# Four PSUM banks for scores and three for row maxima, with the maxima units halved

### What is the reference?

```python
scores = jnp.einsum('bhqd,bhkd->bhqk', q, k) / math.sqrt(hd)
scores = jnp.where(causal, scores, -jnp.inf)
att = jax.nn.softmax(scores, axis=-1)
out = jnp.einsum('bhqk,bhkd->bhqd', att, v)
out = out.transpose(0, 2, 1, 3).reshape(b, l, d)
return out @ Wo.T + bo
```

### What does the change do?

The scores get a fourth bank in the loop, the maxima of groups 2 to 7 three single banks in turn. Each unit of these maxima becomes two, one for each side. A half stands behind a score, by preference one of a head of the other side; so halves can stand behind all four scores of a step, where units stood behind the second and the fourth. The heads of a step are taken in the order 0, 1, 2, 3 instead of 0, 2, 1, 3, that is, side 0 twice and then side 1 twice, in the steps without maxima as well. Each half is reduced by an instruction of its own.

```diff
-HEAD_ORDER = (0, 2, 1, 3)
+HEAD_ORDER = (0, 1, 2, 3)
...
-RING = 3
-WIDE_RING = RING + 2
+RING = 4
+WIDE_RING = RING + 1
...
+    queue = [(g, (0, 1), *unit) for g in range(PAIRED_GROUPS) for unit in MAX_UNITS]
+    for g in range(PAIRED_GROUPS, GROUPS):
...
-                  for hh in (1, 3)]
+                  for hh in range(GH)]
...
+            while left[0] + left[1] and done * sum(room) < passed * WORK:
+                side = 1 - HEAD_ORDER[place[2]] // 2
+                if not left[side] or len(left[side]) < len(left[1 - side]) - 2:
+                    side = 1 - side
+                n = left[side].pop(0)
+                plan.setdefault(place, []).append(("max", len(queue), 0))
+                queue.append((g, (side,), *MAX_UNITS[n]))
+                done += COST[n] / 2
...
+    single, wide = itertools.cycle((3, 2, 0)), itertools.cycle((0, 2))
...
+                users += [((kind, k), (next(single if (g, s) <= (GROUPS - 2, MAX_END) else wide),))
+                          for kind, k, part in extras(g, s, hh) if kind != "o" or part == 0]
...
             n = score_place(b)
-            return bank[n][:, :] if n < RING else slot[n - RING][:, 1, :]
+            return bank[n][:, :] if n < 3 else slot[n - 3][:, 1, :]
...
                 for k, sl in enumerate(slots):
-                    for side in range(2):
+                    for side in sides:
                         rows = slice(SIDE * side, SIDE * side + QK_ROWS)
-                        last = pe.matmul(ps[:, side, k * n:(k + 1) * n], queries(g)[rows, sl, i * P:(i + 1) * P],
+                        last = pe.matmul(to[side][:, k * n:(k + 1) * n], queries(g)[rows, sl, i * P:(i + 1) * P],
...
-                dve.tensor_reduce(per_head[:, :, slots[0]:slots[-1] + 1], scores, AX.X, ALU.max
-                                  ).then_inc(S["max_free"], 1)
+                else:
+                    scores = bank_of(("max", u))[:, 0:len(slots) * n].rearrange("p (k n) -> p k n", n=n)
+                    per_head = to[:, 2 * sides[0] + slots[0]:2 * sides[0] + slots[-1] + 1]
+                dve.tensor_reduce(per_head, scores, AX.X, ALU.max).then_inc(S["max_free"], 1)
```

More of the change, by code:

```diff
@@ L18 @@
+import itertools
 from contextlib import ExitStack
@@ L268, in score_place, with max_base @@
     return b % RING if b < WIDE_FROM else (b - WIDE_FROM) % WIDE_RING
+PAIRED_GROUPS = 2
+HALVES = 2 * UNITS
+def max_base(g):
+    return UNITS * min(g, PAIRED_GROUPS) + HALVES * max(0, g - PAIRED_GROUPS)
 def max_plan():
     plan = {}
-    for g in range(2, GROUPS):
-        first = 0 if g == 2 else STEPS * (g - 2) + MAX_START
+    queue = [(g, (0, 1), *unit) for g in range(PAIRED_GROUPS) for unit in MAX_UNITS]
+    for g in range(PAIRED_GROUPS, GROUPS):
+        first = 0 if g == PAIRED_GROUPS else STEPS * (g - 2) + MAX_START
         places = [(p // STEPS, p % STEPS, hh) for p in range(first, STEPS * (g - 1) + MAX_END + 1)
-                  for hh in (1, 3)]
+                  for hh in range(GH)]
         room = [GH * step_width(s) - 2 * VECTOR_COLUMNS * ((q, s) in DIVIDE_AT or (q, s) in SPLIT_AT)
                 for q, s, _ in places]
-        n = 0
+        left = [list(range(UNITS)), list(range(UNITS))]
         done = passed = 0
@@ L284, in max_plan @@
             passed += r
[L285 to L293, removed]
+            while left[0] + left[1] and done * sum(room) < passed * WORK:
[6 more added lines that the diff above has]
+                done += COST[n] / 2
+        assert not left[0] + left[1]
+    return plan, queue
+MAX_PLAN, MAX_QUEUE = max_plan()
 def extras(g, s, hh):
@@ L326, in psum_users @@
         users += [("m", 0)] if g == 0 else [("max", u) for u in units_between(g, at, PLACES)]
-    users += [(kind, k) for g in range(GROUPS) for s in range(STEPS) for hh in range(GH)
-              for kind, k, part in extras(g, s, hh) if kind != "o" or part == 0]
-    return [(user, (2 * (n % 2), 2 * (n % 2) + 1)) for n, user in enumerate(users)]
+    users = [(user, (2 * (n % 2), 2 * (n % 2) + 1)) for n, user in enumerate(users)]
+    single, wide = itertools.cycle((3, 2, 0)), itertools.cycle((0, 2))
+    for g in range(GROUPS):
+        for s in range(STEPS):
+            for hh in range(GH):
+                users += [((kind, k), (next(single if (g, s) <= (GROUPS - 2, MAX_END) else wide),))
+                          for kind, k, part in extras(g, s, hh) if kind != "o" or part == 0]
+    return users
 USERS = psum_users()
@@ L473, in bank_of, with last_of, max_ps @@
             return slot[n // 2][:, n % 2, :]
+        def last_of(b, n):
+            before = [u for u, at in USERS[:n] if b in at]
+            if not before:
+                return None
+            kind, k = before[-1]
+            count = {"s": 7 * k + 1, "p": 2 * k + 2, "q": k, "k": k}.get(kind, k + 1)
+            return S["t_lo" if kind == "s" else f"{kind}_free"], count
+        def max_ps(u):
+            return [slot[n // 2][:, n % 2, :] for n in USERS[USER_AT[("max", u)]][1]]
         def freed(user):
             n = USER_AT[user]
[L478 to L485, removed]
+            waits = [last_of(b, n) for b in USERS[n][1] if last_of(b, n)]
             return waits[:1] if len(set(str(w) for w in waits)) == 1 else waits
@@ L506, in score_ps @@
             n = score_place(b)
-            return bank[n][:, :] if n < RING else slot[n - RING][:, 1, :]
+            return bank[n][:, :] if n < 3 else slot[n - 3][:, 1, :]
         def numerator_ps(half):
-            return slot_of(("n", 0))[:, 0, :] if half == 0 else bank[0][:, :]
+            return bank_of(("n", 0)) if half == 0 else bank[0][:, :]
         def upper_ps(half, part):
-            return slot_of(("b", 0))[:, 0, :] if half == 0 else bank[part][:, 0:HALF // 2]
+            return bank_of(("b", 0)) if half == 0 else bank[part][:, 0:HALF // 2]
         def upper_columns(half, part):
@@ L1217, in maxima @@
             def maxima(u):
-                g = u // UNITS
-                i, slots, c, n = MAX_UNITS[u % UNITS]
+                g, sides, i, slots, c, n = MAX_QUEUE[u]
                 wait_slot(pe, ("max", u))
-                if u % UNITS == 0:
+                if u == max_base(g):
                     pe.wait_ge(S[f"stacks{g % STACKS}"], 128 * (g // STACKS + 1) + 32 * (g % STACKS >= 2))
@@ L1225, in maxima @@
                 diagonal = c + n == (i + 1) * P
-                ps = slot_of(("max", u))
+                to = {side: max_ps(u)[k] for k, side in enumerate(sides)}
                 for k, sl in enumerate(slots):
-                    for side in range(2):
+                    for side in sides:
                         rows = slice(SIDE * side, SIDE * side + QK_ROWS)
-                        last = pe.matmul(ps[:, side, k * n:(k + 1) * n], queries(g)[rows, sl, i * P:(i + 1) * P],
+                        last = pe.matmul(to[side][:, k * n:(k + 1) * n], queries(g)[rows, sl, i * P:(i + 1) * P],
                                          keys(g)[rows, sl, c:c + n], start=(k == 0),
@@ L1234, in maxima @@
                     for part in range(2):
-                        for side in range(2):
+                        for side in sides:
                             rows = slice(SIDE * side, SIDE * side + SIDE)
                             for k in range(len(slots)):
-                                last = pe.matmul(ps[:, side, (k + 1) * n - P:(k + 1) * n], late_row[rows, part, :],
+                                last = pe.matmul(to[side][:, (k + 1) * n - P:(k + 1) * n], late_row[rows, part, :],
                                                  late_key[rows, part, :], start=False,
@@ L1245, in turn_maxima @@
                 wait_slot(pe, ("m", g))
-                pe.transpose(slot_of(("m", g))[0:GH * NT, 0, 0:P],
+                pe.transpose(bank_of(("m", g))[0:GH * NT, 0:P],
                              maxcol[:, g % 2].rearrange("p h i -> p (h i)"), ident[:]).then_inc(S["m_ready"], 1)
@@ L1309, in score @@
                 elif at == 0 and WIDE_FROM <= b < WIDE_FROM + WIDE_RING:
-                    pe.wait_ge(S["max_free"], GROUPS * UNITS)
+                    pe.wait_ge(S["max_free"], max_base(GROUPS))
                 elif at == 0 and b >= WIDE_FROM:
@@ L1315, in score @@
                     pe.wait_ge(S["y_free"], NT)
+                if b == RING - 1:
+                    pe.wait_ge(*last_of(1, len(USERS)))
                 if s == 0 and place == 0:
@@ L1385, in _ @@
                                     wait_slot(pe, ("o", u))
-                                last = out_project(slot_of(("o", u))[:, 0, :], u, part, part == 0, part == KD - 2)
+                                last = out_project(bank_of(("o", u)), u, part, part == 0, part == KD - 2)
                                 if part == KD - 2:
@@ L1683, in row_max @@
             def row_max(u):
-                g = u // UNITS
-                i, slots, c, n = MAX_UNITS[u % UNITS]
+                g, sides, i, slots, c, n = MAX_QUEUE[u]
```

(21 more changed lines are left out.)

### What did one profiled run look like?

How to read it: one execution, slowest core, us unless ns; L and a number is a source line. 1 busy time by engine, 2 the same in 40 slices (tenths; PEclk the granted TensorE clock), 3 DMA queues, 4 the chain that set the end, 5 groups by cost and what they waited for, 6 DMA issues and landing times.

```text
span 619.6 us, 9491 instructions
## 1 busy us (share of the span) xinstructions
PE 604.0 (97%) x3758; PEld 401.3 (65%) x3758; DVE 373.8 (60%) x554; ACT 293.6 (47%) x513; POOL 77.6 (13%) x106
## 2 busy tenths in 40 slices
PE   8999999999999999999999999999999999999997
PEld 7778888877888887777677764435444444444444
DVE  6786644146645234876846255668898878881225
ACT  4646333125433122523212114677787777776773
POOL 3000000000000000502211113021212121121210
PEclk9999999999999999999999998699999999999999
DMA  5524333112111202477913735151717341001003
GB/s 172 205 73 132 102 103 108 62 35 69 42 60 34 69 34 69 131 171 243 152 26 133 145 127 94 22 104 39 117 31 118 72 72 28 22 19 31 13 15 136
DMA packets 24068, 53.14 MB, mean 86 GB/s; under 512 B 8384, under 2 KB 8896, under 8 KB 24016
## 3 DMA queue, kind: packets, MB, share of 16 engines
q1 hardware_dynamic: 23736, 51.96, 32.7%
q0 software_dynamic: 288, 0.58, 0.4%
HBM read 39.63 MB, written 10.60 MB: 81 GB/s over the span
## 4 chain that ended last, share of the span: by engine, by line
PE 83%; DVE 7%; ACT 5%; DMA 2%; issue 2%; SPq 0%; DVEq 0%; ACTq 0%
PE bank L1336 12%; PE bank L1319 10%; PE bank L1014 9%; PE slot L1014 8%; PE slot L1016 8%; PE bank L1016 8%; PE slot L1015 8%; PE bank L1015 8%; PE slot L1230 6%; ACT probs L997 3%; PE slot L1238 2%; DMA stage<-in_stream 2%; PE slot L1319 1%; DVE maxcol L1692 1%; PE slot L1030 1%
## 5 line engine op out<-in xcount | busy, mean ns | idle before, releaser
L997 ACT ACTIVATE probs<-bank 128x512 f32<-128x512 f32 (+2 forms) x294 | 144.3, 564 | 51.0 <-PE bank L1319 47.5
L1692 DVE TENSOR_REDUCE maxcol<-slot 128x2 f32<-128x1024 f32 (+2 forms) x112 | 125.1, 1142 | 32.5 <-PE slot L1230 16.4
L1014 PE MATMUL slot<-xt_hi,ring_hi 128*128 128x512 f32 (+2 forms) x240 | 94.0, 392 | 1.8 <-DVE h_lo L1590 1.1
L1016 PE MATMUL slot<-xt_hi,ring_lo 128*128 128x512 f32 (+2 forms) x240 | 93.6, 390 | 0.0
L1015 PE MATMUL slot<-xt_lo,ring_hi 128*128 128x512 f32 (+2 forms) x240 | 93.5, 389 | 0.0
L1336 PE MATMUL bank<-probs,v_sb 128*32 128x512 f32 (+3 forms) x768 | 85.5, 519 | 0.1
L1319 PE MATMUL bank<-qst,kst 50*128 50x512 f32 (+3 forms) x275 | 75.2, 437 | 4.5 <-ACT probs L997 3.0
L1319 PEld LDWEIGHTS bank<-qst,kst 50*128 50x128 f32 x275 | 34.1, 195 | 61.7 <-ACT probs L997 54.3
L787 POOL TENSOR_SCALAR_AFFINE_SELECT probs<-probs 128x512 f32<-128x512 f32 x64 | 41.9, 655 | 185.1 <-ACT probs L997 185.1
L1692 DVE TENSOR_REDUCE maxrest<-slot 128x2 f32<-128x768 f32 (+3 forms) x48 | 49.9, 1046 | 19.7 <-PE slot L1238 19.5
L1230 PE MATMUL slot<-kst,qst 48*128 48x512 f32 (+3 forms) x288 | 58.3, 396 | 0.3 <-DVE maxcol L1692 0.3
(11 more groups left out here) (221 smaller groups left out, 871.1 us busy)
## 6 DMA issues: line engine op xcount, KB each, us to landing
stage<-in_stream SPq DMA_DIRECT2D x43, 512.0 KB, 3.4
qst<-heads_dram SPq DMA_DIRECT2D x12, 256.0 KB, 5.5
kst<-heads_dram SPq DMA_DIRECT2D x12, 256.0 KB, 8.1
heads_dram<-attn_hi SPq DMA_DIRECT2D x4, 512.0 KB
heads_dram<-attn_lo SPq DMA_DIRECT2D x4, 512.0 KB
out_y<-x_sb SPq DMA_DIRECT2D x8, 256.0 KB, 2.2
stage<-u_sb SPq DMA_DIRECT2D x56, 32.0 KB, 2.0
stage<-den_dram SPq DMA_DIRECT2D x14, 128.0 KB
```

What stands on the lines that cost most here:

```text
L997: act.activation(probs[:, to:to + heads, 0:n], score_ps(b)[:, 0:heads * n].rearrange("p (h n) -> p h n", n=n), ACT.Exp, scale=HD ** -0.5). ...
L1014: pe.matmul(out_ap, a[0], b[0], start=start, stop=False)
L1016: return pe.matmul(out_ap, a[1], b[0], start=False, stop=stop)
L1692: dve.tensor_reduce(per_head[:, :, slots[0]:slots[-1] + 1], scores, AX.X, ALU.max).then_inc(S["max_free"], 1)
```

### How fast was the old version?

| what | value |
|---|---|
| time, median of 2 runs | 625.24 us (621.29 and 629.18) |
| the profiled execution's own time | 621.35 us |
| its span | 619.6 us |
| TensorE matmul busy | 604.0 us, 97% |
| VectorE busy | 373.8 us, 60% |
| ScalarE busy | 293.6 us, 47% |

### Faster or slower?

The kernel now needs 1.9% more time.

The kernel after takes 638.49 us (median of 11 runs, 628.98 to 657.78), the kernel before, run beside it, 621.24 us (median of 10, 616.86 to 629.49). The ratio is 1.0189, with a 95% interval of 1.0133 to 1.0246: 1.9% slower. The ratio leaves out the executions in which TensorE's clock was halved for much longer than usual, while the medians, and the one profile of the kernel after, hold them.

A forecast was written before the change was run, and what follows sets the result against it. The prediction took TensorE to set the pace with maxima while itself held up by waits. From 625.2 us it took 3 for the stage with maxima and added 2 for the tail: about 624 us, range 615 to 634.

The forecast's parts named there:

- the stage with maxima: Loop part with maxima, 161 us before: forecast at 158 us, 3 less, as TensorE's waits are partly removed.
- its floor: VectorE's work in the loop with maxima, about 147 of 161 us after the change; not expected to be reached.
- VectorE's added work: Maxima's reductions: two halves cost 0.168 us more than one unit, 20.2 us for 120 units.
- The tail: Loop behind the last maxima: three passes a step instead of two, 3.6 us in all, counted as 2 us.
- The gain from the fourth score bank: Loop with maxima: scores run one exponential further ahead, removing part of TensorE's waits; within the stage's 3 us.
- the reading that TensorE could do the same work in less: Loop with maxima: two 512-column maxima of different sides pass in 0.24 us, the single score behind holds TensorE 0.67.
- The way to slower that was named: VectorE's idle time mostly structural: half of its added 20.2 us lengthens the stage, tail pays 3.6; about 639 us.

### Why was the prediction wrong?

The forecast was 624 us, no change within 2%, with a range of 615 to 634; its sum started from 625.2 us for the kernel before, which took 621.2 us beside the kernel after. Measured were 638.5 us and a ratio of 1.019 (1.013 to 1.025).

**The main cause** is that the maxima lost a bank. The change took one of their four PSUM banks and gave it to the scores. Three banks hold 1.5 units ahead of VectorE instead of 2, and whenever VectorE is a little late, TensorE stops at the next half with the scores and weighed values behind it. With the bank given back and the halves and the order of heads as changed, the kernel took 618.1 us, 0.997 of the kernel before (0.993 to 1.001). From causal mask to causal mask of the probabilities, a group of heads without a stretch at half clock takes 28.5 to 29.7 us with three banks, 27.1 to 28.4 with four, and 27.2 to 28.2 in the kernel before. With three banks but half the columns in each reduction the kernel took 614.5 us, 0.990 (0.981 to 0.999), so that the fourth score bank does no harm where VectorE is quick. Whether it does any with whole reductions is not shown, as no kernel had three banks for each. Four for each, with one for the weighed values, would be nine, and PSUM has eight.

**The step that failed** is the one that put the stage with maxima at 158 us, 3 less than before, with the three one-bank buffers counted only as something that keeps VectorE from its floor. The stage took 171 us instead of 161, in the trace of a kernel that differs from the kernel after only in the order of heads behind the maxima. The buffers were themselves the limit: the waits of TensorE's weight loads for a bank of maxima rose from 7.8 us in the kernel before, in 26 places, to 12.6 in the kernel after, in 40, and each holds up what stands behind it. The 4.8 us more are about half of the 10 us; how the rest divides is not shown. The busy time of VectorE in the stage is 134.7 of 171 us, 79%: an engine need not be full to hold another; it is enough that it is late by more than the banks hold. In the stage that kernel also ran longer at the lower clock (a mean of 0.92 against 0.94, some 4 of the 10 us at most). The clock fell to 1.2 GHz at 468 us, just behind a 0.56 us stop of TensorE for such a bank at 467.3, and stayed there for 10 us; behind an equal stop at 530.7 it stayed at 2.4. With four banks for maxima no such stretch stands between 398 and 616 us. That the stops bring the clock down was not tried by itself, and stays open.

**VectorE's added work** was mis-sized: 20.2 us were counted for 120 halved units (0.168 us each), and its busy time rose by 9.0 us (from 373.8 to 382.8). The two durations that the figure came from, 1.216 and 0.692 us, each hold a part in which the next reduction has already begun. In the traces two whole 1024-column reductions in a row take 2.35 us together, two halves in a row 1.28 us. The first is from the timeline of the kernel before, the second from that of the kernel after with the old order in the tail:

```profile
513.50 2.35 DVE L1692 TENSOR_REDUCE maxcol<-slot 128x2 f32<-128x1024 f32 x2
```

```profile
520.89 1.28 DVE L1728 TENSOR_REDUCE maxcol<-slot 128x1 f32<-128x512 f32 x2
```

So in a row the second whole reduction starts 1.13 us behind the first, the second half 0.60 us: a split unit takes 1.20 us in place of 1.13, about 0.07 us more, or some 8 us for 120, near the 9.0 measured.

**The tail** was counted at 2 us, 3.6 at most, for scores of one side in a row. It costs less than 0.1 us: between the same two causal masks behind the last maxima it takes 42.96 us in the kernel before and 43.04 in a kernel with the new order, and putting the old order back there gave no gain (a ratio of 1.030, 1.016 to 1.044).

**The gain from the fourth score bank** was right in kind: in the window from 410 to 544 us, the waits of the scores' weight loads for an exponential fall from 46.6 us, 82 times, in the kernel before to 31.3, 48 times, in the kernel after.

```profile
PEld bank L1319 <- ACT probs L997: 46.6, 82, 0.8
```

```profile
PEld bank L1347 <- ACT probs L1024: 31.3, 48, 0.8
PEld slot L1256 <- DVE maxcol L1723: 5.9, 20, 0.4
...
PEld slot L1256 <- DVE maxrest L1723: 3.9, 10, 0.7
```

But no run shows a gain in time from it, and the reading that TensorE could do the same work in less was too hopeful. With VectorE lightened in both kernels, a group without a stretch at half clock took 26.8 to 27.5 us with the change and 26.6 to 27.0 without it: what the scores no longer wait for is not gained; where it goes is not shown.

**The way to slower that was named**, 639 us through VectorE's idle time being structural and half of its added work lengthening the stage, named the right engine and came near the measured time by luck, as neither of its terms held: the added work was less than half as large, the tail was free, and it is the room ahead of VectorE, more than the work on it, that cost the time.

The Trainium skill (Perfetto Trace Analysis, Identifying Performance Opportunities) says that the same gap repeating on the engine that should be full can mean that PSUM or SBUF has no room for the next tile. The trace agrees: TensorE's longest stop for a bank of maxima, 0.56 us, stands in the same step of two groups, at 467.3 and at 530.7 us.

### What carries over to other kernels?

Count a ring of PSUM banks in time of its consumer, not in tiles: halving the tiles and going from two double banks to three single ones is a cut from 2048 to 1536 columns of room, whatever the number of buffers says. Moving a bank from one ring to another is likely to pay only if the ring that gives it isn't the one whose consumer is late; look, for each ring, at who waits for its release, and at what else the consumer does in between. To tell "too much work on an engine" from "too little room ahead of it", lighten that engine in one run and give the bank back in another.

### What was not expected of the hardware?

- Back-to-back reductions on VectorE overlap: two of 512 columns take 1.28 us where one takes 0.68, so the cost of more of them is read from start to start, not from the duration of one.
- A mask product over all 128 rows in place of two over 64 made the kernel slower, 1.053 of the kernel before against 1.019, although there are half as many: in the step that was looked at, nothing of either side passes beside it (0.43 us from the half to its mask, 0.34 with one side).
- Products that lost their partner of the other side showed no cost: the causal masks in the kernel before (a ratio of 1.003, 0.999 to 1.007), the scores behind the last maxima (43.04 us against 42.96).
